# Gate rows shared between ScalarE and VectorE, the first norm moved into the composing, and layer-0 scores that wait per head

### Which function is being tuned?

```python
mod = (_silu(L0_c) @ L0_wmod).reshape(L0_c.shape[0], 6, 1, -1)
sa, ca, ga, sb, cb, gb = (mod[:, 0], mod[:, 1], mod[:, 2], mod[:, 3], mod[:, 4], mod[:, 5])
ga = (2 * (ga >= 0) - 1) * jnp.maximum(jnp.abs(ga), 0.25)
gb = (2 * (gb >= 0) - 1) * jnp.maximum(jnp.abs(gb), 0.25)
h = _layernorm(x, axis=-1) * (1 + ca) + sa
x = x + ga * _L0_attn_ref(h, ...)
...
# inside _L0_attn_ref
q_lat = q @ q2l_w.T + q2l_b
k_lat = k @ kv2l_w.T + kv2l_b
v_lat = v @ kv2l_w.T + kv2l_b
q_lat = q_lat * cos + _rotate_half(q_lat) * sin
k_lat = k_lat * cos + _rotate_half(k_lat) * sin
q_for_k = q_lat @ wqk_w.T + wqk_b
att = jnp.einsum('bhql,bhkl->bhqk', q_for_k, k_lat) * L ** (-0.5)
att = jnp.where(causal[None, None], att, -jnp.inf)
att = jax.nn.softmax(att, axis=-1)
y_lat = jnp.einsum('bhqk,bhkl->bhql', att, v_lat)
y = y_lat @ l2o_w.T + l2o_b
```

### What was edited?

The gate rows are computed another way. TensorE rotates through four banks instead of two. ScalarE copies the row out of PSUM and takes its absolute value, and also makes layer 1's shift and scale rows; VectorE takes the maximum with 0.25 and joins the sign bit to it by bitwise operations; three rows may be under way. The columns of the gates, which nothing reads, are no longer multiplied, and the others are copied in one instruction. The norm of the first batch is computed within `compose_latent` instead of at the start of layer 0. In layer 0, TensorE waits for each head's bank before that head's matmul and signals each head, and VectorE waits for each head.

```diff
--- before.py
+++ after.py
@@ -157,12 +157,15 @@
 
 def setup(nc, t, dram, weights):
 
+    ROWS_AHEAD = 3
+    SIGN = -(1 << 31)
     with ExitStack() as ctx:
         open_sb(nc, ctx, t, cT=([P, LAYERS * B], F32), sil=([P, LAYERS * B], F32),
                 wmod=([P, LAYERS, 6 * C], F32), sil_rep=([P, LAYERS * B, P], F32),
-                g_sign=([P, 2 * C], F32), g_abs=([P, 2 * C], F32))
+                g=([P, ROWS_AHEAD, 2 * C], F32), g_abs=([P, ROWS_AHEAD, 2 * C], F32), plus=([P, 2, B], F32))
         open_sems(nc, ctx, t, "setup_", "c_loaded wmod_loaded sil_done rep_done const_done id_zero id_done "
-                  "mod_ps rows_ps mod_done sign_done abs_done rows_done")
+                  "mod_ps rows_ps mod_done taken plus_done abs_done rows_done")
+        BANKS = [t.ps_s[i // 2][:, (i % 2) * CHUNK:(i % 2 + 1) * CHUNK] for i in range(4)]
         with nc.Block() as block:
             @block.sync
             def _(sp):
@@ -192,13 +195,24 @@
             def _(act):
                 act.wait_ge(t.c_loaded, 16)
                 nc.scalar.activation(t.sil[:, :], t.cT[:, :], ACT.Silu).then_inc(t.sil_done, 1)
+                for n in range(LAYERS * B):
+                    l, b = n // B, n % B
+                    ps = BANKS[n % 4]
+                    act.wait_ge(t.rows_ps, n + 1)
+                    if n >= ROWS_AHEAD:
+                        act.wait_ge(t.rows_done, n - ROWS_AHEAD + 1)
+                    if l == 1:
+                        nc.scalar.copy(t.sa_rows[:, b, :], ps[:, 2 * C:3 * C])
+                        nc.scalar.activation(t.ca_rows[:, b, :], ps[:, 3 * C:4 * C], ACT.Identity, bias=1.0)
+                    nc.scalar.activation(t.g[:, n % ROWS_AHEAD, :], ps[:, 0:2 * C], ACT.Identity, bias=0.0).then_inc(t.taken, 1)
+                    nc.scalar.activation(t.g_abs[:, n % ROWS_AHEAD, :], ps[:, 0:2 * C], ACT.Abs).then_inc(t.taken, 1)
 
             @block.tensor
             def _(pe):
                 pe.wait_ge(t.sil_done, 1)
                 pe.wait_ge(t.wmod_loaded, 16)
                 for l in range(LAYERS):
-                    for j in range(6):
+                    for j in (SA, CA, SB, CB):
                         at = (l * 6 + j) * B
                         mm = nc.tensor.matmul(t.ps_o[0][:, at:at + B], t.wmod[:, l, j * C:(j + 1) * C],
                                               t.sil[:, l * B:(l + 1) * B], start=True, stop=True)
@@ -206,9 +220,9 @@
                 pe.wait_ge(t.rep_done, LAYERS * B)
                 for n in range(LAYERS * B):
                     l = n // B
-                    if n >= 2:
-                        pe.wait_ge(t.rows_done, n - 1)
-                    ps = t.ps_t[n % 2]
+                    if n >= 4:
+                        pe.wait_ge(t.taken, 2 * (n - 3))
+                    ps = BANKS[n % 4]
                     for i, j in enumerate((GA, GB) + ((SA, CA) if l == 1 else ())):
                         mm = nc.tensor.matmul(ps[:, i * C:(i + 1) * C], t.sil_rep[:, n, :],
                                               t.wmod[:, l, j * C:(j + 1) * C], start=True, stop=True)
@@ -220,32 +234,22 @@
                 for n in range(LAYERS * B):
                     nc.vector.tensor_copy(t.sil_rep[:, n, :], t.sil[:, n:n + 1].to_broadcast([P, P]))\
                         .then_inc(t.rep_done, 1)
+                nc.vector.memset(t.plus[:, 0, :], 0.0).then_inc(t.plus_done, 1)
+                nc.vector.memset(t.plus[:, 1, :], 1.0).then_inc(t.plus_done, 1)
+                dve.wait_ge(t.plus_done, 2)
                 dve.wait_ge(t.mod_ps, 1)
-                for l in range(LAYERS):
-                    for j in range(6):
-                        at = (l * 6 + j) * B
-                        nc.vector.tensor_scalar(t.modT[:, at:at + B], t.ps_o[0][:, at:at + B],
-                                                1.0 if j in (CA, CB) else 0.0, None, ALU.add).then_inc(t.mod_done, 1)
+                columns = "p (k g b) -> p k g b"
+                nc.vector.tensor_tensor(t.modT[:, :].rearrange(columns, g=3, b=B)[:, :, 0:2, :],
+                                        t.ps_o[0][:, 0:LAYERS * 6 * B].rearrange(columns, g=3, b=B)[:, :, 0:2, :],
+                                        t.plus[:, :, :].unsqueeze(1).to_broadcast([P, LAYERS * 2, 2, B]), ALU.add)\
+                    .then_inc(t.mod_done, 1)
                 for n in range(LAYERS * B):
-                    l, b = n // B, n % B
-                    ps = t.ps_t[n % 2]
-                    dve.wait_ge(t.rows_ps, n + 1)
-                    if n >= 1:
-                        dve.wait_ge(t.rows_done, n)
-
-                    nc.vector.tensor_scalar(t.g_sign[:, :], ps[:, 0:2 * C], 0.0, 2.0, ALU.is_ge, ALU.mult)\
-                        .then_inc(t.sign_done, 1)
-                    dve.wait_ge(t.sign_done, 2 * n + 1)
-                    nc.vector.tensor_scalar(t.g_sign[:, :], t.g_sign[:, :], -1.0, None, ALU.add).then_inc(t.sign_done, 1)
-                    dve.wait_ge(t.sign_done, 2 * n + 2)
-                    nc.vector.tensor_tensor(t.g_abs[:, :], ps[:, 0:2 * C], t.g_sign[:, :], ALU.mult).then_inc(t.abs_done, 1)
-                    if l == 1:
-                        nc.vector.tensor_copy(t.sa_rows[:, b, :], ps[:, 2 * C:3 * C]).then_inc(t.mod_done, 1)
-                        nc.vector.tensor_scalar(t.ca_rows[:, b, :], ps[:, 3 * C:4 * C], 1.0, None, ALU.add)\
-                            .then_inc(t.mod_done, 1)
+                    g, size = t.g[:, n % ROWS_AHEAD, :], t.g_abs[:, n % ROWS_AHEAD, :]
+                    dve.wait_ge(t.taken, 2 * n + 2)
+                    nc.vector.tensor_scalar(size, size, 0.25, None, ALU.max).then_inc(t.abs_done, 1)
                     dve.wait_ge(t.abs_done, n + 1)
-                    nc.vector.scalar_tensor_tensor(out=t.gate_rows[:, n, :], in0=t.g_abs[:, :], scalar=0.25,
-                                                   in1=t.g_sign[:, :], op0=ALU.max, op1=ALU.mult)\
+                    nc.vector.scalar_tensor_tensor(out=t.gate_rows[:, n, :].bitcast(I32), in0=g.bitcast(I32), scalar=SIGN,
+                                                   in1=size.bitcast(I32), op0=ALU.bitwise_and, op1=ALU.bitwise_or)\
                         .then_inc(t.rows_done, 1)
 
 
@@ -645,7 +649,7 @@
 LQ, LRQ, LK, LRK, LV = range(5)
 
 
-def compose_latent(nc, t):
+def compose_latent(nc, t, norm):
 
     H = 4
     with ExitStack() as ctx:
@@ -658,6 +662,9 @@
                 nc.vector.tensor_copy(t.rep[:, H, :], t.l2ob[:, 0:1].to_broadcast([P, P])).then_inc(t.rep_done, 1)
                 for w in (t.wqk_bd[:, :], t.wqk_b[:, :]):
                     nc.vector.tensor_scalar(w, w, -LATENT_DIM ** -0.5, None, ALU.mult).then_inc(t.const_ready, 1)
+                dve.wait_ge(t.x_loaded, 16)
+                ln_vector_stats(nc, norm, 0)
+                ln_vector_aggregate(nc, dve, norm, 0)
                 dve.wait_ge(t.products_done, 1)
                 nc.vector.tensor_scalar(t.lat_b[:, 0:4], t.ps_o[0][:, 0:4], t.qlb[:, 0:1], None, ALU.add)\
                     .then_inc(t.bias_done, 1)
@@ -677,10 +684,15 @@
                         dst = t.w_lat[:, :, turned, :].rearrange("p g (c two) -> p g c two", two=2)
                         nc.vector.tensor_scalar(dst[:, :, :, 0], src[:, :, :, 1], -1.0, None, ALU.mult).then_inc(t.const_ready, 1)
                         nc.vector.tensor_copy(dst[:, :, :, 1], src[:, :, :, 0]).then_inc(t.const_ready, 1)
+                ln_vector_scale(nc, dve, norm, 0)
                 dve.wait_ge(t.sums_done, 1)
                 nc.vector.tensor_copy(t.lat_b[:, 12:20], t.ps_o[1][:, 0:8]).then_inc(t.const_ready, 1)
                 nc.vector.tensor_tensor(t.out_b_rows[:, :], t.ps_t[1][:, 0:C], t.cpb_rows[:, :], ALU.add)\
                     .then_inc(t.const_ready, 1)
+
+            @block.gpsimd
+            def _(pool):
+                ln_pool_rstd(nc, pool, norm, 0)
 
             @block.tensor
             def _(pe):
@@ -826,11 +838,10 @@
                     if k0 == 0 and i in (0, 4):
                         await_unit_read(pe, n, UNITS.index(("w", i // 4)))
                         pe.wait_ge(t.rope_k, n * NCH + (i // 4 + 1))
-                    pe.wait_ge(t.ev_done, n * (H * NQ) + (H * c + EV0))
                     for h in range(H):
-                        mm = nc.tensor.matmul(SCORES[h][:, 0:k1 - k0], t.qT[quarter(h), side, i * P:(i + 1) * P],
-                                              t.kT[quarter(h), side, k0:k1], start=True, stop=True)
-                    mm.then_inc(t.qk_done, 1)
+                        pe.wait_ge(t.ev_done, (n * NQ + c - 1) * H + (h + 1 + EV0))
+                        nc.tensor.matmul(SCORES[h][:, 0:k1 - k0], t.qT[quarter(h), side, i * P:(i + 1) * P],
+                                         t.kT[quarter(h), side, k0:k1], start=True, stop=True).then_inc(t.qk_done, 1)
 
                 def turn(n, c, units):
                     i, k = turns[c]
@@ -937,10 +948,10 @@
             def _(dve):
```

(7 more changed lines are left out.)

### What does the profiler show before the change?

The page is one execution under the profiler, slowest core; times in us unless marked ns, Lnnn a source line. Parts: engine busy times, 40 slices in busy tenths (PEclk is TensorE's granted clock), DMA queues, the critical chain, the costliest instruction groups (busy, mean ns, idle before and its releaser), DMA issues. The chain is left out here.

```text
span 4353.2 us, 82728 instructions
## 1 busy us (share of the span) xinstructions
PE 4027.4 (93%) x30810; PEld 2654.5 (61%) x30810; DVE 2658.4 (61%) x9101; ACT 2652.4 (61%) x5906; POOL 250.7 (6%) x296
## 2 busy tenths in 40 slices
PE   6999999998986999999999999999869999999997
PEld 4665565656753677775666666666636565655655
DVE  5666666564554422226767767677677767677676
ACT  1777777784334333337767767677547667676674
POOL 0111111110013000000000000000000000000000
PEclk7999999999998999999999999999989999999998
DMA  2000000001000000000000000000000000000000
GB/s 75 2 2 2 2 2 2 2 2 50 1 1 0 1 1 1 1 1 27 7 7 7 7 7 7 7 7 6 1 6 8 7 7 7 7 8 7 7 7 20
DMA packets 22130, 35.23 MB, mean 8 GB/s; under 512 B 4314, under 2 KB 18531, under 8 KB 21219
## 3 DMA queue, kind: packets, MB, share of 16 engines
q1 hardware_dynamic: 21730, 29.94, 2.2%
HBM read 27.84 MB, written 2.10 MB: 7 GB/s over the span
## 5 line engine op out<-in xcount | busy, mean ns | idle before, releaser
L597 ACT COPY pT_L<-ps_t 128x512 f32<-128x512 f32 (+1 forms) x1280 | 644.3, 546 | 638.4 <-PE ps_t L392 633.6
L589 ACT ACTIVATE sc_L<-sc_L,low_L 128x128 f32<-128x128 f32 (+7 forms) x1024 | 797.2, 780 | 23.2 <-DVE low_L L490 19.7
L392 PE MATMUL ps_t<-ident,sc_L 128*128 128x128 f32 x4608 | 662.2, 280 | 40.4 <-DVE sc_L L500 22.2
L392 PEld LDWEIGHTS ps_t<-ident,sc_L 128*128 128x128 f32 x4608 | 504.7, 141 | 296.8 <-issue 182.6
L381 PE MATMUL ps_s<-kT_L,qT_L 64*128 64x512 f32 (+3 forms) x3072 | 644.1, 521 | 4.2 <-DVE sc_L L484 1.7
L405 PE MATMUL ps_o<-pT_L,vv_L 128*64 128x256 f32 (+1 forms) x5120 | 554.5, 363 | 4.9 <-DVE oT_L L504 4.9
L500 DVE TENSOR_SCALAR sc_L<-sc_L,rinv_L 128x128 f32<-128x128 f32 (+7 forms) x1024 | 486.1, 517 | 18.3
L405 PEld LDWEIGHTS ps_o<-pT_L,vv_L 128*64 128x64 f32 x5120 | 347.8, 137 | 235.3 <-issue 41.8
L381 PEld LDWEIGHTS ps_s<-kT_L,qT_L 64*128 64x128 f32 x3072 | 248.7, 185 | 289.8 <-issue 170.5
L490 DVE CUSTOM_DVE_ANT_0 sc_L<-ps_s,mask_L 128x128 f32<-128x128 f32 (+3 forms) x512 | 230.5, 488 | 298.7 <-PE ps_s L381 298.7
L484 DVE TENSOR_SCALAR_CACHE_REDUCE sc_L<-ps_s 128x512 f32<-128x512 f32 x512 | 332.2, 686 | 125.2 <-PE ps_s L381 125.2
(11 more groups left out here) (334 smaller groups left out, 5435.2 us busy)
## 6 DMA issues: line engine op xcount, KB each, us to landing
wbuf_L<-in_wqkv SPq DMA_DIRECT2D x64, 192.0 KB, 2.3
f_w<-in_f_w SPq DMA_DIRECT2D x2, 2304.0 KB, 11.9
f_w<-in_f_w SPq DMA_DIRECT2D x2, 1024.0 KB, 6.5
out_x<-x SPq DMA_DIRECT2D x4, 512.0 KB, 3.2
wmod<-in_wmod SPq DMA_DIRECT2D x1, 1536.0 KB, 6.9
w_out<-in_w_out SPq DMA_DIRECT2D x2, 512.0 KB, 4.5
cos<-in_cos SPq DMA_DIRECT2D x1, 512.0 KB, 4.4
sin<-in_sin SPq DMA_DIRECT2D x1, 512.0 KB, 5.4
```

Of the source, the lines that this page charges most:

```text
L392: mm = nc.tensor.transpose(TURNED[c % 2][:, (q * H + h) * P:(q * H + h + 1) * P], t.sc[:, i % SLOTS, h, (k + q) * P:(k + q + 1) * P], t.id ...
L589: nc.scalar.activation(t.sc[:, i % SLOTS, h, 0:w], t.sc[:, i % SLOTS, h, 0:w], ACT.Exp, bias=t.low[:, r:r + 1], scale=-1.0, accum_out=t.rs ...
L597: nc.scalar.copy(t.pT[:, i // 2 % 2, k * H:(k + m) * H, (i % 2) * P:(i % 2 + 1) * P], TURNED[c % 2][:, 0:m * H * P].rearrange("p (j c) -> ...
```

### What were the times without the change?

| | |
|---|---|
| median of 3 runs | 4353.37 us (4352.77 to 4357.56) |
| the profiled execution: its own time, and its span | 4355.18 us, 4353.2 us |
| busy in the span: PE, DVE, ACT, POOL | 93%, 61%, 61%, 6% |
| 20 to 50 us (gate rows): DVE busy, PE busy, granted clock | 26.57 us, 18.22 us, 0.79 |
| 50 to 62 us (composing): DVE busy, PE busy, granted clock | 2.62 us, 9.78 us, 0.64 |
| 62 to 85 us (rest of composing, first norm, first units): PE busy, granted clock | 14.35 us, 0.65 |
| 160 to 500 us (layer 0): PE, ACT, DVE busy of 340 us, granted clock | 311.93, 263.14, 217.22 us, 0.99 |

### Faster or slower?

The edit saved 0.87% of the run time.

| | before | after |
|---|---|---|
| median | 4353.41 us (4352.77 to 4357.56, 4 runs) | 4315.72 us (4314.89 to 4319.00, 4 runs) |
| span of the profiled execution | 4353.2 us | 4313.4 us |

The change saves 37.7 us; the ratio is 0.9913 with a 95% interval of 0.9898 to 0.9929. The predicted 4318 us was 2.3 us off.

The account below looks back on a forecast made before the run. The prediction took three stages as bounds: VectorE's gate rows in the setup, the composing with the norm, and layer 0's waits between TensorE and VectorE. Setup and composing 22 us plus layer 0 13 us made 35 us: 4318 us, range 4297 to 4336.

Parts of the forecast that it names:

- Columns: Setup: a third of TensorE's 48 small matmuls go; with the one-instruction column copy the rows come forward about 4 us.
- Gate rows: Setup: with engines overlapping, a row costs about 0.85 us, 1.3 us in layer 1; 15 to 16 us instead of 29.6.
- Norm: Composing: statistics, aggregation and power move under TensorE's products, scaling stays on VectorE; transposes start 4 us nearer composing's end.
- Layer 0: Head-by-head waits gain half of TensorE's idle time before scores, 20 us, less some 7 us: 13 us.
- the prediction's 7 us for added costs: Layer 0: deduction for extra waits and increments and for waits that move to the pT copies.
- The counter-case: Layer 0's heads pulled apart, 0.2 us per chunk, 38 us; low-clock setup gives only 15 us: about 4376 us; slower 0.03.

### Why the total was right, and where one step was wrong

The main cause of the measured outcome is the setup. In the traces 25.4 of the 39.8 us lie before the first projection of layer 0, and with only layer 0's waits put back the kernel still took 4329.7 us, 23.7 us less than before. The other 14.0 us are mostly layer 0's waits, and most of those are won because VectorE may begin on the first head. The prediction gave 22 us and 13 us; it came within 3 us of the 37.7 us measured although one of its steps did not hold.

**Columns: right.** The prediction brought the rows forward by about 4 us. TensorE's small matmuls fell from 10.37 to 6.96 us, and the first gate row was taken up at 16.18 instead of 20.30 us, 4.1 us earlier.

**Gate rows: right in kind, 2 to 3 us short.** It gave 0.85 us a row, 1.3 us in layer 1, and 15 to 16 us for the stage. The stage took 12.9 us instead of 29.65 us; in five other traces with the same code for the rows it took 13.4 to 14.2 us, the difference lying in one row of layer 1, for a cause that is not shown. The first rows did take 0.85 us, but by luck: there ScalarE waited 0.20 us a row for TensorE, which was busy without a break from 15 to 25 us, and the prediction had not priced TensorE. Layer 1's rows took 0.9 us and the last eight 0.67 us. The step that was off is that I added durations: two ScalarE passes of 0.38 us as 0.76 us. On ScalarE the second starts 0.28 us after the first, and VectorE's two operations follow each other at 0.33 us, so in the last eight rows VectorE is the longer side at 0.66 us. The Trainium skill (Perfetto Trace Analysis, Optimizing Scalar/DVE Operations) says that the write-acknowledgement half of a profiled instruction overlaps with the next one. The trace agrees that they overlap: starts 0.28 us apart at durations of 0.38 us. That ScalarE and VectorE overlap is most of the gain: with one row under way instead of three, a row took 1.54 us, the stage 25.9 us, and the kernel 4328.0 us in its one run.

**Norm: right in the stage.** It gave 4 us. From the start of the composing to the first projection the kernel before takes 24.18 us (50.35 to 74.53 us) and the changed one 19.72 us (29.45 to 49.17 us), 4.5 us less, although the scaling now stands in the composing with its 2.14 us. With the norm put back alone that stretch is 24.3 us again. The whole kernel then took 4318.3 us, only 2.6 us more, with overlapping runs, so its worth in the whole time stays open.

**Layer 0: nearly the right number, by the wrong step and so by luck.** The prediction counted half of TensorE's 41.7 us of idle time before the scores as gain, less some 7 us for increments and moved waits, 13 us in all; layer 0 became 14.7 us shorter. With TensorE waiting for each bank and VectorE still waiting for the whole chunk, that idle time fell from 42.9 to 6.6 us and the kernel gained nothing (4329.3 against 4329.7 us): the scores' busy time grew by 41.4 us instead. In its trace 3.4 us less of the clock was granted over layer 0, so at an equal clock these waits would be worth an estimated 3 us, still far from the 13 us. Two facts of the traces explain it. TensorE takes its instructions in program order, so a chunk whose heads are released one by one holds it longer: at one spot of that kernel the eight matmuls of four heads span 3.34 us, with nothing else between them.

```profile
71.72 3.34 PE L843 MATMUL ps_s<-kT_L,qT_L 32*128 32x512 f32 x8
```

And four heads run side by side in the time of one, so the first three being done early does not shorten the last. This is a chunk of four heads, and one product on all 128 rows with as many columns, from the changed kernel:

```profile
470.58 1.14 PE L843 MATMUL ps_s<-kT_L,qT_L 32*128 32x512 f32 x8
...
480.22 1.02 PE L827 MATMUL ps_o<-hT_L,w_lat 128*128 128x512 f32 x2
```

A single head can be seen where the fourth was released last. Its weight load begins at 74.59 us, and the chunk ends at 75.71 us (73.79 + 1.92):

```profile
73.79 1.92 PE L843 MATMUL ps_s<-kT_L,qT_L 32*128 32x512 f32 x8
...
74.59 0.29 PEld L843 LDWEIGHTS ps_s<-kT_L,qT_L 32*128 32x128 f32 x2 [0.32 <-DVE low_L L961]
```

So four heads take 1.14 us, one full product 1.02 us, and one head on 32 rows by itself 1.12 us. VectorE, which waited for the fourth head, waited as long as before: 193.0 us over layer 0 against 192.4 us.

What counts is when VectorE may begin. With the signals alone head by head the kernel took 4321.7 us, 8.1 us less than without them. With both it took 4315.7 us: the first head's matmul may start when the first bank is free, three evacuations before the last, and VectorE finds it done. At one spot VectorE idled 1.07 us between two chunks while both engines waited for whole chunks; its evacuations then began 2.18 us apart (77.31 and 79.49 us). In the changed kernel they begin 1.25 us apart there, and the idle gap is gone:

```profile
73.84 0.69 DVE L961 CUSTOM_DVE_ANT_0 sc_L<-ps_s,mask_L 128x512 f32<-128x512 f32 x1
...
74.45 0.42 DVE L973 COPY oR_L<-ps_o 128x256 f32<-128x256 f32 x1
74.79 0.17 DVE L967 RECIPROCAL rinv_L<-rsum_L 128x4 f32<-128x4 f32 x1
75.09 0.69 DVE L958 TENSOR_SCALAR_CACHE_REDUCE sc_L<-ps_s 128x512 f32<-128x512 f32 x1
```

Over layer 0 VectorE's idle time for scores fell from 192.4 to 174.8 us and layer 0 by 11.6 us. With VectorE waiting for the first head and then only for the last, the kernel took 4316.7 us, within the spread of the change, so the waits in between add nothing that these runs can tell. Of the prediction's 7 us for added costs the traces show little: the wait for the pT copies rose from 6.7 to 7.5 us, and the signals alone raised the scores' busy time from 180.9 to 181.6 us.

**The counter-case: seen, but harmless.** The prediction feared that the heads are pulled apart at 0.2 us a chunk, 38 us in all. The busy time of the scores did grow, by 30.3 us (181.4 to 211.7 us), 0.16 us for each of 192 chunks. It cost nothing, because it falls where TensorE waited before: together with the idle time the scores take 224.1 us before and 216.6 us after. The counter-case also had a setup whose clock stays low and that gives only 15 us. In the composing the granted clock did stay low, at 0.59, and 25.4 us were won even so. The Trainium skill (TensorE: Matmul & The Clock Gate, Why this matters for your kernels) calls a single increment on the last of several tiles sound and puts each one saved at about 26 ns; for three more in each of 192 chunks that would be an estimate of 15 us by that figure of the Trainium skill. Here the measurement decides the other way: with one increment for each head, and VectorE waiting for each, the kernel was 8.1 us faster and the scores' busy time only 0.7 us longer, since the reader of the tiles is what the loop waits for.

### What carries over to other kernels?

Idle time in front of an engine that works in order is a gain only if something later ends earlier: ask which instruction the other engine waits for, and whether that one moves. Where two engines hand buffers back and forth, split both hand-overs: releasing each buffer alone gave 0 us (an estimated 3 us at an equal clock), announcing each result alone 8 us, both 14 us. When several short operations follow on one engine, price them from start to start and not by their durations, price every engine of the chain, and let the two engines that share them work on different rows.

### What did the runs show of the hardware?

- Matmuls on separate groups of 32 rows that are released one by one overlap less, and the engine counts as busy for longer at the same work: with the change the scores' busy time rose from 181.4 to 211.7 us while one record stayed at 541 and 546 ns, and TensorE's busy time over layer 0 rose from 851.06 to 873.52 us while the stage became 14.7 us shorter.
- The granted clock moves single traces by a few us. From 870 to 935 us after the first scores of layer 0 it was 0.95 in the kernel before and 1.00 in the one with only the setup changed, whose layer 0 was 3.1 us shorter with the same waits.
